# Building the constants in two groups, two fixed rows on ScalarE, and another operand order for one VectorE instruction

## The chip, the cores and the metric

One Trainium2 chip, all 8 cores. Each core runs the same program on its own 16 of the 128 batch entries. The time of a run is that of the slowest core, in microseconds (us). A profiled execution gives, for the slowest core, one row per instruction; its span is the time from the first to the last instruction. Engines are TensorE (PE in the rows; PEld is its weight load), VectorE (DVE), ScalarE (ACT), GpSimd (POOL) and SyncE (SP), which issues the loads and stores.

## The reference

`x` is (128, 120, 512), `adj` is (120, 120) and symmetric. The part that matters here is the eigenvector matrix of the normalised Laplacian:

```python
degv = A.sum(axis=0) + A.sum(axis=1) - jnp.diagonal(A)
dinv = degv ** (-0.5)
Ln = dinv[:, None] * (jnp.diag(degv) - A) * dinv[None, :]
_, U = jnp.linalg.eigh(Ln)
agg = jnp.einsum('vn,bvd->bnd', U, relu(layernorm(x)))
```

Then, for each batch entry, two dense layers, an attention block over pooled columns, a batch-norm, a product with `U` again, the residual, a second layer norm and a product with `adj * adj`. Every core computes `U` for itself and then its own 16 entries.

## The kernel before

The program is written by hand, one instruction stream per engine, and every order between engines is a semaphore: `.then_inc(sem, 1)` at the producer, `wait_ge(sem, n)` at the consumer. Within an engine, instructions run in the order of the text. N is 120.

**Constants.** GpSimd (from line 975) fills some two dozen tables: memsets first, then a wait on `const0` for the zeroed ones, then `affine_select` for the diagonals, then `iota` tables. Each of them counts on `const`, and TensorE (line 1278), VectorE (line 389), ScalarE (line 1099) and GpSimd itself (line 1017) wait for all 25. Among the tables are `ident` (the identity, used by every TensorE transpose), `hident`, `deltaI`, `refl` (nine 120-column rows of Householder work columns), `x2H` and `x2L` (121 x 2048 each, of which the last partition holds fixed values for the batches), `ident15`, `ident2`, `nlater`, `flip` and the `iota` tables for the eigenvalue search.

**Set-up.** SyncE's first load brings the reversed adjacency into `arev_s` (semaphore `adj_loaded`). TensorE transposes it (line 1280); VectorE forms row and column sums and the degree (lines 398 to 406); GpSimd raises the degree to -0.5 (line 1015, waiting for `pow_in`); VectorE and TensorE form the scaled Laplacian `A` (line 415).

**Reduction loop.** 118 steps (`for k in range(STEPS)`) bring `A` to tridiagonal form. Step k works on n = 119 - k rows. On VectorE it is `reflect(k, n)`, lines 436 to 486: a reciprocal of a dot product (line 437), the square root from ScalarE (line 1116), `u1_norm` (line 457), `U_HAT` (465), `share` (468), the new diagonal `Db[:, k + 1]` (471), the next column in `refl` (474), `scale_back` (475), `gap_` (479), `D_COL` (482) and `GAP_COL` (485). `gap_` reads the old diagonal, which TensorE transposes at line 1305 as soon as GpSimd has its column (line 1037). GpSimd's `mcol` (line 1030) waits for `GAP_COL`; TensorE transposes it (line 1286), ScalarE scales `urow_outer` and `mrow_outer` with it (lines 1105 and 1109), and GpSimd subtracts both from `A` (lines 1033 and 1039, each an n x n pass over two SBUF operands). VectorE's three-operand instructions all go through one helper and carry its line, 381.

**After the loop.** VectorE searches the eigenvalues (sweeps from line 542) with tables that GpSimd derives at lines 1019 to 1022 (`nlow`, `lam_grid`, `lam_cell`, `lam_fine`; `low_ready`, `tables_ready`). In the shade of it ScalarE, GpSimd and TensorE normalise and project the 16 entries. Then the eigenvectors, and the pipelined batches.

Of the kernel before, what the change touches and what calls it, by code (L numbers as in the profile page):

```python
# [5 lines left out]
def spectral_attention_mix(  # L6
# [52 lines left out]
    GAP_COL, D_COL, U_BESIDE, U_HAT, U_AGAIN, COLUMN_A, A_COLUMN, UNIT, ZERO = range(9)  # L59

    ctx = ExitStack()
    with ctx:
# [105 lines left out]
        Db = sb("Db", [N, N])  # L168
# [10 lines left out]
        half16 = sb("half16", [N, N], BF16)  # L179
# [45 lines left out]
        const0 = sem("const0")  # L225
# [94 lines left out]
        def column_of(k, w=1):  # L320
            return columns[:, k:k + w]
# [29 lines left out]
        CONSTS = 25  # L351
# [6 lines left out]
        def _(dve):  # L358
# [21 lines left out]
            def stt(out_, a, s_, b, op0, op1):  # L380
                return dve.scalar_tensor_tensor(out=out_, in0=a, scalar=s_, in1=b, op0=op0, op1=op1)  # L381
# [15 lines left out]

            step(dve.tensor_reduce(col(ROW_SUM), arev_s[:, :], AX.X, ALU.add))
# [16 lines left out]
            stt(A[:, :], lap[:, :], col(DEGREE_INV_ROOT), bank[1][0:N, 0:N], ALU.mult, ALU.mult).then_inc(A_ready, 1)  # L415
            dve.wait_ge(A_ready, 1)
# [7 lines left out]
            def reflect(k, n):  # L424
# [46 lines left out]
                step(stt(Db[0:n, k + 1:k + 2], inv_s, proj[:, 0:1], root, ALU.mult, ALU.mult))  # L471
# [25 lines left out]
            mark['tridiagonal'] = here()  # L497

# [475 lines left out]
        def _(pool):  # L974
            pool.memset(ones[:, :], 1.0).then_inc(const, 1)
            pool.memset(exponents[:, 0:1], 0.5).then_inc(const, 1)
            pool.memset(exponents[:, 1:2], -0.5).then_inc(const, 1)
# [6 lines left out]
            pool.memset(ident[:, :], 0.0).then_inc(const0, 1)  # L984
            pool.memset(ident15[:, :], 0.0).then_inc(const0, 1)
            for dst, value in ((hident, 0.0), (ident2, 0.0), (deltaI, 0.0), (nlater, -1.0), (flip, 0.0), (Db, 0.0)):
                pool.memset(dst[:, :], value).then_inc(const0, 1)
            pool.memset(refl[:, :, :], 0.0).then_inc(const0, 1)
            pool.memset(u1_norm[:, :, :], 0.0).then_inc(const0, 1)
            pool.memset(scale_back[:, :], 1.0).then_inc(const, 1)  # L990
            pool.wait_ge(const0, 10)

            pool.affine_select(out=ident[:, :], in_=ident[:, :], compare_op=ALU.not_equal, fill=1.0,
                               base=0, pattern=[[-1, 128]], channel_multiplier=1).then_inc(const, 1)
            pool.affine_select(out=ident15[:, :], in_=ident15[:, :], compare_op=ALU.not_equal, fill=1.5,
                               base=0, pattern=[[-1, 128]], channel_multiplier=1).then_inc(const, 1)
            for dst, value in ((hident, 0.5), (ident2, 2.0), (deltaI, DELTA), (refl[:, UNIT, :], 1.0)):
                pool.affine_select(out=dst[:, :], in_=dst[:, :], compare_op=ALU.not_equal, fill=value,
                                   base=0, pattern=[[-1, N]], channel_multiplier=1).then_inc(const, 1)
            pool.affine_select(out=refl[:, U_HAT, :], in_=refl[:, U_HAT, :], compare_op=ALU.not_equal, fill=1.0,  # L1000
                               base=-1, pattern=[[-1, N]], channel_multiplier=1).then_inc(const, 1)
            pool.affine_select(out=nlater[:, :], in_=nlater[:, :], compare_op=ALU.is_gt, fill=0.0,
                               base=0, pattern=[[-1, N]], channel_multiplier=1).then_inc(const, 1)
            pool.affine_select(out=flip[:, :], in_=flip[:, :], compare_op=ALU.not_equal, fill=1.0,
                               base=1 - N, pattern=[[1, N]], channel_multiplier=1).then_inc(const, 1)
# [5 lines left out]


            def power(dst, src, e, n, counted):
                pool.wait_ge(pow_in, n)
                pool.tensor_tensor(out=dst, in0=src, in1=exponents[0:N, e:e + 1], op=ALU.pow).then_inc(counted, 1)

            pool.wait_ge(const, CONSTS)
            power(column_of(DEGREE_INV_ROOT), column_of(DEGREE), 1, 1, powed)
            pool.tensor_tensor(out=nlow[:, :], in0=nlater[:, :], in1=hident[:, :], op=ALU.subtract).then_inc(low_ready, 1)
            pool.tensor_scalar(lam_grid[:, :], grid[0:N, :], GRID, LO, ALU.mult, ALU.add).then_inc(tables_ready, 1)  # L1020
            pool.tensor_scalar(lam_cell[:, :], fvec[0:N, :], WIDTHS[0], LO, ALU.mult, ALU.add).then_inc(tables_ready, 1)
            pool.tensor_scalar(lam_fine[:, :], fvec[0:N, :], WIDTHS[1], None, ALU.mult).then_inc(tables_ready, 1)
# [17 lines left out]
            power(column_of(BN_INV_STD), column_of(BN_VAR_EPS), 1, 2, powed)  # L1040

# [225 lines left out]
        def _(te):  # L1267
# [10 lines left out]
            te.wait_ge(const, CONSTS)  # L1278
# [30 lines left out]

            te.wait_ge(dve_steps, mark['tridiagonal'])  # L1310
# [206 lines left out]
```

## Time and profile before

| | us |
|---|---|
| median of 3 runs | 619.64 |
| lowest and highest of the runs | 619.54 and 631.73 |
| the profiled execution's own time | 619.32 |
| its span, slowest core | 617.6 |

The span is cut into 40 equal slices of 15.4 us; each digit below is the busy share of a slice in tenths, PEclk the granted TensorE clock in tenths of full speed:

```profile
PE   1898888877766655444177672760158999999993
DVE  2899999999999999998998989999946888999972
ACT  0344444444444445455386571221014588777782
POOL 7344444444444444433235220001001144455433
PEclk9999999999999999999996585555558999999996
DMA  5900000000000000000000000000000001111112
```

The first slice is the set-up, the next eighteen the reduction loop, then the eigenvalue search, and the last dozen the batches. How the rows of later sections read: in a timeline, start, duration, engine, line, operation, output and inputs, shapes, and in brackets the idle time before the instruction and what ended it. All times are in us unless marked ns.

### The profile page before, as it was taken

The numbers are of one execution on the slowest core, as the hardware profiler recorded it, in microseconds if no ns is written. First come the engines' busy times: TensorE is split into PE (matmuls) and PEld (weight loads), VectorE is DVE, ScalarE is ACT, GpSimd is POOL, SyncE is SP. The second block draws the span as 40 slices with busy tenths as digits, with TensorE's granted clock in tenths as the row PEclk, the third lists the DMA queues.
The fourth block names the chain that finished last, engine by engine and source line by source line (L and its number), as shares of the span: only waits on it lengthen the run. The fifth ranks groups of instructions, "written<-read, shape, count | busy, mean of one in ns | idle before, by whom it ended". The sixth has DMA issues, their size and how long they took to land.

```text
span 617.6 us, 10761 instructions; the slowest of 8 cores (614.3 to 617.6 us)
## 1 busy us (share of the span) xinstructions
PE 422.1 (68%) x2334; PEld 323.9 (52%) x2334; DVE 541.3 (88%) x3653; ACT 299.0 (48%) x941; POOL 227.3 (37%) x713
## 2 busy tenths in 40 slices
PE   1898888877766655444177672760158999999993
PEld 0666666555444333222176662650046888888861
DVE  2899999999999999998998989999946888999972
ACT  0344444444444445455386571221014588777782
POOL 7344444444444444433235220001001144455433
PEclk9999999999999999999996585555558999999996
DMA  5900000000000000000000000000000001111112
GB/s 99 230 2 1 2 1 1 2 1 2 1 3 1 2 2 2 1 2 1 1 2 2 1 2 0 2 1 1 0 0 2 0 2 33 33 33 33 28 39 64
DMA packets 7104, 9.69 MB, mean 16 GB/s; under 512 B 2317, under 2 KB 2949, under 8 KB 7039
## 3 DMA queue, kind: packets, MB, share of 16 engines
q1 hardware_dynamic: 7039, 9.01, 6.0%
q14 instruction: 47, 0.39, 0.2%
q8 instruction: 18, 0.29, 0.2%
HBM read 5.07 MB, written 3.93 MB: 15 GB/s over the span
## 4 chain that ended last, share of the span: by engine, by line
DVE 52%; PE 28%; POOL 8%; ACT 6%; issue 5%; POOLq 0%; DVEq 0%; ACTq 0%
DVE inv_pivots L552 7%; PE bank L1269 7%; DVE Qt L556 6%; PE bank L1274 4%; PE bank L1275 4%; PE bank L1276 4%; DVE reflect_cols L381 3%; PE bank L1305 3%; DVE refl L381 2%; DVE u_norm L381 2%; DVE refl L465 2%; DVE reflect_cols L450 2%; DVE reflect_cols L479 2%; DVE Db L381 2%; DVE reflect_cols L437 2%
## 5 line engine op out<-in xcount | busy, mean ns | idle before, releaser
L1121 ACT ACTIVATE refl<-refl,scale_back 118x1 f32<-118x1 f32 (+58 forms) x118 | 34.7, 294 | 105.0 <-DVE scale_back L475 105.0
L1030 POOL TENSOR_SCALAR mcol<-refl 118x1 f32<-118x1 f32 (+58 forms) x118 | 33.4, 283 | 86.6 <-DVE refl L485 86.6
L552 DVE RECIPROCAL inv_pivots<-Qt 120x14 f32<-120x14 f32 x354 | 60.9, 214 | 0.3
L1286 PE MATMUL bank<-ident,mcol 118*118 118x118 f32 (+58 forms) x118 | 38.5, 326 | 30.9 <-POOL mcol L1030 28.9
L1305 PE MATMUL bank<-ident,refl 119*119 119x119 f32 (+58 forms) x118 | 38.9, 329 | 25.5 <-POOL refl L1037 21.8
L1269 PE MATMUL bank<-refl,reflect_cols 119*119 119x2 f32 (+58 forms) x236 | 42.8, 250 | 18.6 <-DVE reflect_cols L381 12.2
L1033 POOL TENSOR_TENSOR A<-A,urow_outer 118x118 f32<-118x118 f32 (+58 forms) x118 | 36.5, 309 | 50.7 <-ACT urow_outer L1105 50.7
L1269 PEld LDWEIGHTS bank<-refl,reflect_cols 119*119 119x119 f32 (+58 forms) x236 | 32.5, 192 | 39.7 <-DVE reflect_cols L381 39.7
L556 DVE TENSOR_TENSOR Qt<-Dl,inv_pivots 120x14 f32<-120x14 f32 x354 | 49.2, 174 | 0.0
L1269 PE MATMUL bank<-refl 119*119 119x6 f32 (+58 forms) x236 | 43.4, 254 | 6.3 <-DVE refl L381 3.7
L1269 PEld LDWEIGHTS bank<-refl 119*119 119x119 f32 (+58 forms) x236 | 32.6, 192 | 25.3 <-DVE refl L381 25.2
L1116 ACT ACTIVATE reflect_cols<-reflect_cols 119x1 f32<-119x1 f32 (+58 forms) x118 | 23.9, 203 | 44.6 <-DVE reflect_cols L437 41.2
L1078 POOL TENSOR_TENSOR hpL<-hp,hpH 121x512 fp32r<-121x512 f32 x16 | 22.2, 1388 | 56.1 <-ACT hpH L1244 56.1
L1269 PE MATMUL bank<-refl,A 119*119 119x1 f32 (+58 forms) x236 | 40.5, 240 | 0.0
L1109 ACT ACTIVATE mrow_outer<-bank,refl 118x118 f32<-118x118 f32 (+58 forms) x118 | 36.1, 306 | 8.8 <-PE bank L1286 2.1
L1286 PEld LDWEIGHTS bank<-ident,mcol 118*118 118x118 f32 (+58 forms) x118 | 17.4, 147 | 40.2 <-POOL mcol L1030 38.2
L1105 ACT ACTIVATE urow_outer<-bank,mcol 118x118 f32<-118x118 f32 (+58 forms) x118 | 35.8, 303 | 4.1 <-POOL mcol L1030 0.4
L1082 POOL TENSOR_TENSOR x2L<-h,x2H 120x512 fp32r<-120x512 f32 x16 | 20.6, 1285 | 46.4 <-ACT x2H L1251 46.4
L1343 PE MATMUL bank<-signs,half 120*120 120x28 bf16 x177 | 18.5, 248 | 27.9 <-ACT signs L1159 27.9
L1269 PEld LDWEIGHTS bank<-refl,A 119*119 119x119 f32 (+58 forms) x236 | 37.2, 212 | 0.0
L1305 PEld LDWEIGHTS bank<-ident,refl 119*119 119x119 f32 (+58 forms) x118 | 17.6, 149 | 35.6 <-POOL refl L1037 35.6
L1039 POOL TENSOR_TENSOR A<-A,mrow_outer 118x118 f32<-118x118 f32 (+58 forms) x118 | 36.2, 307 | 0.2 <-ACT mrow_outer L1109 0.2
(418 smaller groups left out, 1507.4 us busy)
## 6 DMA issues: line engine op xcount, KB each, us to landing
x_all<-in_x_dram SPq DMA_DIRECT2D x4, 960.0 KB, 15.7
out_dram<-o SPq DMA_DIRECT2D x16, 240.0 KB, 2.5
w_s<-in_L_gnn_W_dram SPq DMA_DIRECT2D x2, 256.0 KB
b_s<-in_L_gnn_b_dram SPq DMA_DIRECT2D x1, 240.0 KB
wo_s<-in_L_gnn_wo_w_dram SPq DMA_DIRECT2D x1, 60.0 KB
gwb<-in_L_gnn_g_w_dram SPq DMA_DIRECT2D x1, 60.0 KB
phb<-in_L_gnn_ph_w_dram SPq DMA_DIRECT2D x1, 60.0 KB
thb<-in_L_gnn_th_w_dram SPq DMA_DIRECT2D x1, 60.0 KB
```

The lines of the kernel that those rows point to most:

```text
L381: return dve.scalar_tensor_tensor(out=out_, in0=a, scalar=s_, in1=b, op0=op0, op1=op1)
L552: step(dve.reciprocal(inv_pivots[:, s, :], Qt[:, i - 1, s, :]))
L556: step(dve.tensor_tensor(Qt[:, i, s, :], Dl[:, i, s, :], inv_pivots[:, s, :], op=ALU.subtract))
L1030: pool.tensor_scalar(mcol[0:n, :], refl[0:n, GAP_COL, n - 1:n], -0.5, refl[0:n, D_COL, n - 1:n], ALU.mult, ALU.subtract).then_inc(nm_ready, 1)
L1033: pool.tensor_tensor(out=A1[0:n, 0:n], in0=A[0:n, 0:n], in1=urow_outer[0:n, 0:n], op=ALU.subtract).then_inc(A1_ready, 1)
L1039: pool.tensor_tensor(out=A[0:n, 0:n], in0=A1[0:n, 0:n], in1=mrow_outer[0:n, 0:n], op=ALU.subtract).then_inc(A_ready, 1)
L1105: act.activation(urow_outer[0:n, 0:n], bank[6][0:n, 0:n], ACT.Copy, scale=mcol[0:n, :]).then_inc(urow_outer_ready, 1)
L1109: act.activation(mrow_outer[0:n, 0:n], bank[7][0:n, 0:n], ACT.Copy, scale=refl[0:n, U_HAT, n - 1:n]).then_inc(mrow_outer_ready, 1)
L1121: act.activation(refl[0:r, U_BESIDE, r - 1:r], refl[0:r, U_HAT, r - 1:r], ACT.Copy, scale=scale_back[0:r, k + 1:k + 2]).then_inc(beside_re ...
L1269: return te.matmul(dst, lhsT, rhs, start=True, stop=True)
L1286: te.transpose(bank[7][0:n, 0:n], mcol[0:n, :].broadcast_to([n, n]), ident[0:n, 0:n]).then_inc(mrow_done, 1)
L1305: te.transpose(bank[3][0:n, 0:n], refl[0:n, A_COLUMN, n - 2:n - 1].broadcast_to([n, n]), ident[0:n, 0:n]).then_inc(old_diagonal_done, 1)
```

## The change

The constants are made in two groups. The first, counted by `first_ready` (11), holds `ones`, `ident`, the exponents, `hident`, `deltaI`, `refl`, `Db`, `u1_norm` and `scale_back`; each `affine_select` waits only for the memsets up to its own table (`blank`). Then GpSimd takes the power. The second group, counted by `const` (14), is made behind the power and ahead of the loop; `nlow` and the three search tables are made behind the loop. The two big tables x2H and x2L are filled by ScalarE. TensorE waits for two constants and the load ahead of its first transpose, VectorE for the load, and later for `first_ready` ahead of `half16`, which moves behind `A`. The waits for `const` move behind the loop. In `reflect`, the product `inv_s * proj * root` becomes `proj * inv_s * root`: `proj` (in PSUM) is the first tensor, `inv_s` (SBUF) the per-row scalar, `root` stays the second tensor.

```diff
-            dve.wait_ge(const, CONSTS)
-            dve.wait_ge(adj_loaded, 16)
-            step(dve.tensor_copy(half16[:, :], hident[:, :]))
             step(dve.memset(zeros[:, :], 0.0))
...
+            dve.wait_ge(adj_loaded, 16)
             step(dve.tensor_reduce(col(ROW_SUM), arev_s[:, :], AX.X, ALU.add))
...
             stt(A[:, :], lap[:, :], col(DEGREE_INV_ROOT), bank[1][0:N, 0:N], ALU.mult, ALU.mult).then_inc(A_ready, 1)
+            dve.wait_ge(first_ready, FIRST_TABLES)
+            step(dve.tensor_copy(half16[:, :], hident[:, :]))
             dve.wait_ge(A_ready, 1)
...
-                step(stt(Db[0:n, k + 1:k + 2], inv_s, proj[:, 0:1], root, ALU.mult, ALU.mult))
+                step(stt(Db[0:n, k + 1:k + 2], proj[:, 0:1], inv_s, root, ALU.mult, ALU.mult))
...
+            dve.wait_ge(const, CONSTS)
             dve.wait_ge(loaded, 16 * LOADS)
...
+            pool.memset(ones[:, :], 1.0).then_inc(first_ready, 1)
+            pool.memset(ident[:, :], 0.0).then_inc(blank, 1)
+            pool.memset(hident[:, :], 0.0).then_inc(blank, 1)
+            pool.memset(deltaI[:, :], 0.0).then_inc(blank, 1)
+            pool.wait_ge(blank, 1)
+            pool.affine_select(out=ident[:, :], in_=ident[:, :], compare_op=ALU.not_equal, fill=1.0,
+                               base=0, pattern=[[-1, 128]], channel_multiplier=1).then_inc(first_ready, 1)
+            pool.memset(exponents[:, 0:1], 0.5).then_inc(first_ready, 1)
+            pool.memset(exponents[:, 1:2], -0.5).then_inc(first_ready, 1)
+            pool.memset(refl[:, :, :], 0.0).then_inc(blank, 1)
...
+            pool.memset(Db[:, :], 0.0).then_inc(first_ready, 1)
+            pool.memset(u1_norm[:, :, :], 0.0).then_inc(first_ready, 1)
+            pool.memset(scale_back[:, :], 1.0).then_inc(first_ready, 1)
...
+            pool.wait_ge(first_ready, FIRST_TABLES)
+            power(column_of(DEGREE_INV_ROOT), column_of(DEGREE), 1, 1, powed)
+
+            for dst, value in ((ident15, 0.0), (ident2, 0.0), (nlater, -1.0), (flip, 0.0)):
+                pool.memset(dst[:, :], value).then_inc(blank, 1)
             pool.memset(mixW[:, :], 1.0).then_inc(const, 1)
-            pool.memset(x2H[:, :, :].bitcast(F32), 1.0).then_inc(const, 1)
-            pool.memset(x2L[:, :, :].bitcast(F32), 0.0).then_inc(const, 1)
...
             power(column_of(BN_INV_STD), column_of(BN_VAR_EPS), 1, 2, powed)
+            pool.wait_ge(const, CONSTS)
+            pool.tensor_tensor(out=nlow[:, :], in0=nlater[:, :], in1=hident[:, :], op=ALU.subtract).then_inc(low_ready, 1)
+            pool.tensor_scalar(lam_grid[:, :], grid[0:N, :], GRID, LO, ALU.mult, ALU.add).then_inc(tables_ready, 1)
...
             act.preload_act_table(ACT.Sqrt)
-            act.wait_ge(const, CONSTS)
+            act.wait_ge(first_ready, 1)
+            act.activation(x2H[:, :, :], ones[0:NA, 0:1].unsqueeze(2).broadcast_to([NA, 4, D]), ACT.Copy).then_inc(fixed_rows, 1)
+            act.activation(x2L[:, :, :], ones[0:NA, 0:1].unsqueeze(2).broadcast_to([NA, 4, D]), ACT.Copy, scale=0.0).then_inc(fixed_rows, 1)
...
-            te.wait_ge(const, CONSTS)
+            te.wait_ge(first_ready, 2)
             te.wait_ge(adj_loaded, 16)
...
             mrow(STEPS, 1)
+            te.wait_ge(const, CONSTS)
             te.wait_ge(dve_steps, mark['tridiagonal'])
```

## Rows read from the trace of the kernel before

**Rows 1.** The chain that ended last: start, us, what.
```profile
1.19 1.75 POOL x2H L979
```

**Rows 2.** Timeline of the start, 0 to 16 us, several engines.
```profile
0.79 0.44 SPq L942 DMA_DIRECT2D arev_s<-in_adj_rev_dram  x1
...
5.84 1.00 POOL L988 MEMSET refl<- 120x1080 f32 x1
6.78 0.30 POOL L989 MEMSET u_norm<- 120x240 f32 x1
...
7.32 0.29 POOL L993 TENSOR_SCALAR_AFFINE_SELECT ident<-ident 128x128 f32<-128x128 f32 x1
...
10.21 0.46 PE L1280 MATMUL bank<-ident,arev_s 120*120 120x120 f32 x1 [10.21 <-POOL limits L1009]
...
12.27 0.63 POOL L1015 TENSOR_TENSOR columns<-columns,exponents 120x1 f32<-120x1 f32 x1 [2.11 <-DVE columns L406]
12.87 0.43 POOL L1019 TENSOR_TENSOR nlow<-nlater,hident 120x120 f32<-120x120 f32 x1
13.00 0.38 DVE L411 TENSOR_SCALAR scratch<-ident,columns 120x120 f32<-120x120 f32 x1 [0.51 <-POOL columns L1015]
...
15.69 0.17 DVE L437 RECIPROCAL reflect_cols<-bank 119x1 f32<-119x1 f32 x1 [0.18 <-PE bank L1269]
```

**Rows 3.** DMA issues: output, input, queue, count, size, us from issue to landing.
```profile
arev_s<-in_adj_rev_dram SPq DMA_DIRECT2D x1, 56.2 KB, 1.9
```

**Rows 4.** Timeline, loop step k = 7 (n = 112), second half.
```profile
36.12 0.42 POOL L1039 TENSOR_TENSOR A<-A,mrow_outer 112x112 f32<-112x112 f32 x1
36.16 0.21 DVE L381 SCALAR_TENSOR_TENSOR reflect_cols<-reflect_cols,bank 112x1 f32<-112x1 f32 x1
36.22 0.44 PE L1305 MATMUL bank<-ident,refl 112*112 112x112 f32 x1
36.30 0.26 DVE L381 SCALAR_TENSOR_TENSOR Db<-reflect_cols,bank 112x1 f32<-112x1 f32 x1
36.48 0.20 DVE L381 SCALAR_TENSOR_TENSOR refl<-refl,reflect_cols 111x1 f32<-111x1 f32 x1
36.69 0.22 DVE L479 TENSOR_SCALAR reflect_cols<-Db,bank 111x1 f32<-111x1 f32 x1
```

**Rows 5.** Timeline, the same step, GpSimd's first subtraction and u_norm.
```profile
35.42 0.42 POOL L1033 TENSOR_TENSOR A<-A,urow_outer 112x112 f32<-112x112 f32 x1 [0.47 <-ACT urow_outer L1105]
35.43 0.42 DVE L381 SCALAR_TENSOR_TENSOR u_norm<-reflect_cols,pair_scratch 112x2 f32<-112x2 f32 x1
```

**Rows 6.** The chain of 33.2 to 39 us, by line.
```profile
by line: PE bank L1269 26.1%; PE bank L1305 26.0%; PE bank L1286 15.4%; ACT mrow_outer L1109 12.5%; POOL refl L1037 10.4%; issue 9.0%; PE bank L1307 6.4%; POOLq L1035 0.9%
```

**Rows 7.** Timeline, the same step, from mcol to the old diagonal's column.
```profile
34.66 0.29 POOL L1030 TENSOR_SCALAR mcol<-refl 112x1 f32<-112x1 f32 x1 [0.76 <-DVE refl L485]
35.00 0.44 PE L1286 MATMUL bank<-ident,mcol 112*112 112x112 f32 x1
35.48 0.35 ACT L1109 ACTIVATE mrow_outer<-bank,refl 112x112 f32<-112x112 f32 x1
35.97 0.19 POOL L1037 TENSOR_TENSOR refl<-mrow_outer,A 112x1 f32<-112x1 f32 x1
```

**Rows 8.** Timeline of ScalarE, start and first batch pass.
```profile
0.79 1.28 ACT L1098 ACT_TABLE_LOAD   x1 [0.79 <-PEq L1500]
...
292.78 0.64 ACT L1137 ACTIVATE h<-x_all 120x512 f32<-120x512 f32 x1
```

**Rows 9.** Timeline of GpSimd behind the loop.
```profile
293.59 0.19 POOL L1045 TENSOR_TENSOR ln<-sums,perD 120x1 f32<-120x1 f32 x1 [1.62 <-ACT h L1137]
```

**Rows 10.** Groups by line, VectorE, 15.7 to 153 us, then 153 to 291: count, busy us, mean ns.
```profile
L381 DVE SCALAR_TENSOR_TENSOR Db<-reflect_cols,bank 119x1 f32<-119x1 f32 (+53 forms) x54 | 13.3, 247 | 0.0
...
L381 DVE SCALAR_TENSOR_TENSOR Db<-reflect_cols,bank 65x1 f32<-65x1 f32 (+31 forms) x64 | 13.4, 209 | 0.0
```

**Rows 11.** The page's head: the span over the cores.
```profile
span 617.6 us, 10761 instructions; the slowest of 8 cores (614.3 to 617.6 us)
```

More of the change, by code:

```diff
@@ L224, in spectral_attention_mix @@
         loaded = sem("loaded")
-        const0 = sem("const0")
+        blank = sem("blank")
+        first_ready = sem("first_ready")
+        fixed_rows = sem("fixed_rows")
         const = sem("const")
@@ L350, in spectral_attention_mix @@
         block = ctx.enter_context(nc.Block())
-        CONSTS = 25
+        FIRST_TABLES = 11
+        CONSTS = 14
         LOADS = 19
@@ L974, in _ @@
         def _(pool):
-            pool.memset(ones[:, :], 1.0).then_inc(const, 1)
-            pool.memset(exponents[:, 0:1], 0.5).then_inc(const, 1)
-            pool.memset(exponents[:, 1:2], -0.5).then_inc(const, 1)
+            pool.memset(ones[:, :], 1.0).then_inc(first_ready, 1)
[3 more added lines that the diff above has]
+            pool.wait_ge(blank, 1)
@@ new lines, in _ @@
+            pool.wait_ge(blank, 3)
+            pool.affine_select(out=deltaI[:, :], in_=deltaI[:, :], compare_op=ALU.not_equal, fill=DELTA,
+                               base=0, pattern=[[-1, N]], channel_multiplier=1).then_inc(first_ready, 1)
+            pool.wait_ge(blank, 4)
+            pool.affine_select(out=refl[:, UNIT, :], in_=refl[:, UNIT, :], compare_op=ALU.not_equal, fill=1.0,
+                               base=0, pattern=[[-1, N]], channel_multiplier=1).then_inc(first_ready, 1)
@@ new lines, in _, with power @@
+            pool.affine_select(out=refl[:, U_HAT, :], in_=refl[:, U_HAT, :], compare_op=ALU.not_equal, fill=1.0,
+                               base=-1, pattern=[[-1, N]], channel_multiplier=1).then_inc(first_ready, 1)
+            pool.memset(Db[:, :], 0.0).then_inc(first_ready, 1)
+            pool.memset(u1_norm[:, :, :], 0.0).then_inc(first_ready, 1)
+            pool.memset(scale_back[:, :], 1.0).then_inc(first_ready, 1)
+            def power(dst, src, e, n, counted):
+                pool.wait_ge(pow_in, n)
+                pool.tensor_tensor(out=dst, in0=src, in1=exponents[0:N, e:e + 1], op=ALU.pow).then_inc(counted, 1)
@@ L983, in _ @@
             pool.memset(perD[:, 1:2], -1.0 / D).then_inc(const, 1)
[L984 to L1005, printed above, removed]
             pool.memset(ones16[:, :], 1.0).then_inc(const, 1)
@@ L1010, in _ @@
                           allow_small_or_imprecise_dtypes=True).then_inc(const, 1)
[L1013 to L1022, printed above, removed]
+            pool.wait_ge(blank, 8)
+            pool.affine_select(out=ident15[:, :], in_=ident15[:, :], compare_op=ALU.not_equal, fill=1.5,
+                               base=0, pattern=[[-1, 128]], channel_multiplier=1).then_inc(const, 1)
+            pool.affine_select(out=ident2[:, :], in_=ident2[:, :], compare_op=ALU.not_equal, fill=2.0,
+                               base=0, pattern=[[-1, N]], channel_multiplier=1).then_inc(const, 1)
+            pool.affine_select(out=nlater[:, :], in_=nlater[:, :], compare_op=ALU.is_gt, fill=0.0,
+                               base=0, pattern=[[-1, N]], channel_multiplier=1).then_inc(const, 1)
+            pool.affine_select(out=flip[:, :], in_=flip[:, :], compare_op=ALU.not_equal, fill=1.0,
+                               base=1 - N, pattern=[[1, N]], channel_multiplier=1).then_inc(const, 1)
             pool.wait_ge(A_ready, 1)
@@ L1040, in _ @@
             power(column_of(BN_INV_STD), column_of(BN_VAR_EPS), 1, 2, powed)
+            pool.wait_ge(const, CONSTS)
+            pool.tensor_tensor(out=nlow[:, :], in0=nlater[:, :], in1=hident[:, :], op=ALU.subtract).then_inc(low_ready, 1)
+            pool.tensor_scalar(lam_grid[:, :], grid[0:N, :], GRID, LO, ALU.mult, ALU.add).then_inc(tables_ready, 1)
+            pool.tensor_scalar(lam_cell[:, :], fvec[0:N, :], WIDTHS[0], LO, ALU.mult, ALU.add).then_inc(tables_ready, 1)
+            pool.tensor_scalar(lam_fine[:, :], fvec[0:N, :], WIDTHS[1], None, ALU.mult).then_inc(tables_ready, 1)
             def mean(t, s):
```

3 lines of the change are left out of this document (added).

## The prediction, written before the changed kernel ran

> **What bounds the kernel now.** I read the page's slices first, then the chain of work that ended last, then the timeline of the start, then one step of the reduction loop.
>
> The chain opens on GpSimd: an early piece is the memset of x2H, 1.75 us [rows 1], and x2L's, of the same size, stands behind it. Nothing else computes meanwhile. TensorE's first transpose (L1280) stands still for 10.21 us and is released by `limits`, the last constant GpSimd writes [rows 2]. It is not released by the data: the adjacency load is issued at 0.79 us and lands 1.9 us later [rows 2, 3], so at about 2.7 us. So 7.5 us of the start are spent waiting for constants, most of which the set-up does not read.
>
> From there the chain runs through VectorE's set-up, GpSimd's power at 12.27 us, and into the loop, whose first instruction is the reciprocal at 15.69 us [rows 2]. The loop's 118 steps follow, then the eigenvalue search and the batches.
>
> Inside a step the reader should look at two things.
>
> First, stalls of VectorE. Line 381 is the helper for three-operand instructions. `share` at 36.16 takes 0.21, though GpSimd's 112x112 subtraction into A began at 36.12; its tensor inputs are one of SBUF and one of PSUM. `Db` at 36.30 takes 0.26, and the next instruction follows 0.18 later, where `Db` itself followed `share` by 0.14, the usual 0.13 to 0.14 [rows 4]. Its tensor inputs, `inv_s` and `root`, both lie in SBUF; only its per-row scalar lies in PSUM. `u_norm`, again two SBUF inputs, begins 0.01 us after GpSimd's A1 subtraction and takes 0.42 [rows 5]. So VectorE instructions with two SBUF tensors stall against GpSimd's large subtractions, and one with a PSUM tensor did not.
>
> Second, what the step waits for. The chain of 33.2 to 39 us, two steps, names TensorE, ScalarE and GpSimd lines but no VectorE line [rows 6]. In the step of that timeline the transpose L1305 begins at 36.22 and lasts 0.44, to 36.66; `gap_` (L479), which waits for it, begins at 36.69, that is 0.03 later [rows 4]. Behind `gap_` come the two instructions that release `mcol`, and `mcol` ends at 34.95, L1286 begins at 35.00 and lasts to 35.44, `mrow_outer` begins at 35.48 and ends at 35.83, and the column for L1305 follows at 35.97 [rows 7]. That is a closed circle, and each joint has little slack; `Db` and `refl` are not in it.
>
> **The change, part by part.**
>
> *Start.* The two memsets of x2H and x2L leave GpSimd, and 14 other constants, `mixW`, `eps` and `ident15` among them, move behind the power. What stays in front of it is: the memset of refl 0.94 (from 5.84 to 6.78), u_norm and scale_back with the wait behind them 0.54 (6.78 to 7.32), five selects at no more than 0.29 each, 1.45 [rows 2]; five square memsets, estimated at 0.15 each, half of u_norm's 0.30 for twice the columns [rows 2], 0.75; two columns of exponents, at most 0.1 each by the same bound, 0.2. Sum 3.9 us, so GpSimd is ready for the power at about 4.7; with 0.3 for each memset it is 5.5.
>
> The other input of the power is the degree. The transpose now needs only `ones` and `ident` and the load. Both constants stand near the head of GpSimd's queue, so the load decides: 2.7 us. From L1280's start (10.21) to the power (12.27) are 2.06 us [rows 2]; so the power can start at about 4.8. GpSimd's own 4.7 is level with it. From 12.27 to the loop's 15.69 are 3.42 us, giving 8.2. Into this stretch comes the cast `half16`, moved between A and the loop's first column. L411, a VectorE pass over 120x120, took 0.38 while `nlow` ran beside it [rows 2]; I take 0.2 for the cast, between 0 (it fits behind A) and 0.4. GpSimd's second group now runs in that stretch, where only `nlow` ran; I add 0.1, between 0 and 0.4. The loop begins at **8.5 instead of 15.69: 7.2 us gained**, with 8.2 and 9.3 (GpSimd's late bound 5.5 plus 3.42 plus 0.4) as ends: 7.5 to 6.4.
>
> *Fixed rows on ScalarE.* Two passes over 121x2048. The nearest row is a 120x512 pass at 0.64 [rows 8]; four times that is 2.6 each, the upper bound, and x2H's 1.75 on GpSimd the lower [rows 1, 8]. They start behind the table load, which ends at 2.07 [rows 8], and end between 5.6 and 7.3. Behind them on ScalarE waits the first square root, wanted at about 8.8 (loop start plus the 0.3 that a reciprocal and its hand-over take). Cost nothing; the cover is 1.5 us.
>
> *After the loop.* `nlow` (0.43) and three small table operations, each no longer than that, move behind the power BN_INV_STD; at most 1.7 us. GpSimd idles 1.62 us there before the first batch mean at 293.59 [rows 9]. Cost 0 to 0.2, taken 0.1. The added waits on `const` are long met there: nothing.
>
> *New diagonal.* `Db` gets `proj` (PSUM) as first tensor, `inv_s` as per-row scalar, `root` as second tensor: one SBUF tensor, the kind of `share`. It should no longer stall. In the first 54 steps `Db` has a mean of 247 ns, in the last 64 one of 209 [rows 10]: 54 x 0.038 = **2.1 us at most**.
>
> How much of it arrives? `refl` follows `Db` and would begin about 0.05 earlier; `Db` was held for 0.18 - 0.13 = 0.05, so GpSimd let it go at 36.35, that is 0.23 after the subtraction's start; `refl` would come at 36.30 + 0.13 = 36.43 and find the way free. But `gap_` then stands 0.03 behind L1305 as before: the saved 0.05 becomes a wait there, and the circle [rows 6, 7] keeps its length. What an earlier `refl` still moves is the start of the next step's dot products and square root, which the circle does not need. So in most of the steps that stall today the gain is given back. I take **0.3 us**, with 0 and 2.1 as the bounds.
>
> Here a rule of the Trainium skill bears on the trace. SBUF — State Buffer, section "Who interferes with whom", says a VectorE instruction with two SBUF inputs contends with a GpSimd instruction that reads SBUF, and one with at most one does not; the trace agrees on `share` and `Db`. It adds that who comes first holds the shared pair for the whole instruction. By that, `refl` (two SBUF inputs) could not start before GpSimd's record ends at 36.54, and the loop would gain nothing or lose (rival 3); today's `refl` already starts at 36.48, which speaks against it.
>
> *Sum.* 7.2 + 0.3 - 0.1 = 7.4 us. The profiled execution took 619.32; less 7.4 is 611.9. The median of the runs, 619.64, lies 0.32 above, so I predict **612.2 us**.
>
> **Rivals.**
> 1. *The diagonal pays in full.* If the hand-over of L1305 to `gap_` (0.03) is not a wait but VectorE simply arriving then, all 2.1 arrive: 610.4. For it: later in the loop VectorE is the longer way. Against it: the chain without VectorE [rows 6]. Chance 0.16.
> 2. *VectorE wins the race for the port at `u_norm`.* An earlier step start puts `u_norm` ahead of A1, which began only 0.01 before it [rows 5]. Then A1 waits for VectorE, and the circle is longer by some 0.05 in up to 30 steps: 1.5 lost, 613.7. Chance 0.07.
> 3. *The pair is held for the whole instruction.* `refl` is put off from 36.48 to 36.54, 0.06 in some 40 steps, 2.4 lost: 614.9. The mechanism is this kernel's A subtraction; the page is named above. Chance 0.03.
> 4. *The new form stalls like the old* (its second tensor is still SBUF). The loop gains nothing: 612.5. Chance 0.05.
> 5. *A slower core spread.* The profiled cores lay between 614.3 and 617.6 [rows 11] on one program. If the slowest core falls 3 us worse: 615.2. Chance 0.07.
> 6. *Slower than before: the fixed rows hold up ScalarE.* Place: the first square root. They decide from 3.4 us each (2.07 + 2 x 3.4 = 8.8), and undo the gain at 7.1 each (16.2): over 620. Against it is the 2.6 bound. Chance 0.02.
>
> **How the numbers follow.** The forecast has 0.60. Its own range is 6.4 to 9.4 us of gain, 610.2 to 613.2. The range for 8 in 10 takes in rivals 1, 2 and 4 and part of 5 and 3: 609.8 to 614.3. Two per cent is about what a measurement of this kernel can tell from no change; that is 12.4 us, below 607.2 or above 632. Faster by over 2% would need start, loop and more together: 0.04. Slower by over 2% only a far stronger form of rival 6 or something unseen: 0.03. Within 2%: 0.93.
>
> **What would show it.** L1280 should begin near 2.7, released by the load, and the loop's first reciprocal near 8.5. ScalarE's two passes should end before 7.5 and the first square root should wait for VectorE. `Db` should have one mean length, about 0.21, in early and late steps; `gap_` should stand 0.03 to 0.04 behind L1305 in the early steps; and from the first reciprocal to the end of the loop (15.69 to 291 now) should be 275 us, less 0.3. If the loop is 2 us shorter, rival 1 holds; if `refl` takes 0.05 longer, rival 3; if A1's records lengthen and L1305 comes later, rival 2. A power that starts past 5.5 us, or a load landing well after 3 us, would make the start wrong.

## The result and the profile after

The changed kernel takes **610.94 us** (median; before in the same runs 619.59): 0.9862 of before, interval 0.9848 to 0.9876. The forecast was 612.2, range 609.8 to 614.3, so it lies inside, 1.3 us below the number; 1.4% is also within the two per cent to which the forecast gave 0.93. In some runs an execution or two were about 2% longer, at a lower granted clock on one die: medians count them, ratios do not. The profiled execution took 610.88 us, 8.44 less than before's 619.32. The slices of its span, 15.2 us each, with the page's head:

```profile
span 609.1 us, 10761 instructions; the slowest of 8 cores (606.8 to 609.1 us)
...
DVE  6999999999999999998998989999936899999972
ACT  4444444444444455545485751230015578777782
POOL 5444444444444444444136210010001244455434
PEclk9999999999999999999995675555559999999996
```

Only the first slice changed much: VectorE's digit there goes from 2 to 6, GpSimd's from 7 to 5, ScalarE's from 0 to 4. The granted clock is high in the start and the loop, as before. The start of the changed kernel, in the timeline:

```profile
0.79 0.44 SPq L946 DMA_DIRECT2D arev_s<-in_adj_rev_dram  x1
...
2.08 1.91 ACT L1113 ACTIVATE x2H<-ones 121x2048 fp32r<-121x2048 f32 x1
...
2.72 0.42 PE L1295 MATMUL bank<-ident,arev_s 120*120 120x120 f32 x1 [2.72 <-DMA arev_s<-in_adj_rev_dram]
...
3.90 1.89 ACT L1114 ACTIVATE x2L<-ones 121x2048 fp32r<-121x2048 f32 x1
...
4.12 0.26 POOL L1002 MEMSET scale_back<- 120x119 f32 x1
...
4.79 0.63 POOL L1006 TENSOR_TENSOR columns<-columns,exponents 120x1 f32<-120x1 f32 x1 [0.41 <-DVE columns L407]
...
7.10 0.22 DVE L418 CAST half<-hident 120x120 bf16<-120x120 f32 x1
...
8.24 0.17 DVE L440 RECIPROCAL reflect_cols<-bank 119x1 f32<-119x1 f32 x1 [0.18 <-PE bank L1284]
...
8.44 0.20 ACT L1131 ACTIVATE reflect_cols<-reflect_cols 119x1 f32<-119x1 f32 x1 [2.65 <-DVE reflect_cols L440]
```

Against [rows 2]: the first transpose begins at 2.72 instead of 10.21 and is now released by the load; the power at 4.79 waits 0.41 for VectorE, not for constants; the loop's first reciprocal comes at 8.24 instead of 15.69. ScalarE's passes of 1.9 us end at 5.79, and the first square root then finds ScalarE idle for 2.65.

The end of the loop is the copy of the reflectors; of before, then of after:

```profile
289.55 0.20 DVE L491 COPY V<-refl 120x118 f32<-120x118 f32 x1
```

```profile
280.90 0.20 DVE L494 COPY V<-refl 120x118 f32<-120x118 f32 x1
```

So the loop (first reciprocal to this copy) went from 289.55 - 15.69 = 273.86 to 280.90 - 8.24 = 272.66: 1.20 shorter. What follows went from 617.6 - 289.55 = 328.05 to 609.1 - 280.90 = 328.20. The account is 7.45 + 1.20 - 0.15 = 8.5 us, and 8.44 is there.

VectorE's groups by line (count, busy us, mean ns, idle before). First before, 15.7 to 153 us, beside [rows 10]; then after, 8 to 140; then after, 141 to 281:

```profile
L381 DVE SCALAR_TENSOR_TENSOR u_norm<-reflect_cols,pair_scratch 119x2 f32<-119x2 f32 (+54 forms) x55 | 20.0, 363 | 0.0
L479 DVE TENSOR_SCALAR reflect_cols<-Db,bank 118x1 f32<-118x1 f32 (+53 forms) x54 | 11.6, 214 | 0.3
L381 DVE SCALAR_TENSOR_TENSOR refl<-refl,reflect_cols 118x1 f32<-118x1 f32 (+53 forms) x54 | 11.4, 211 | 0.0
L460 DVE TENSOR_TENSOR reflect_cols<-deltaI,reflect_cols 118x1 f32<-118x1 f32 (+54 forms) x55 | 8.0, 146 | 0.0
```

```profile
L384 DVE SCALAR_TENSOR_TENSOR u_norm<-reflect_cols,pair_scratch 119x2 f32<-119x2 f32 (+52 forms) x53 | 13.2, 248 | 0.0
L384 DVE SCALAR_TENSOR_TENSOR refl<-refl,reflect_cols 118x1 f32<-118x1 f32 (+51 forms) x52 | 12.9, 249 | 0.0
L463 DVE TENSOR_TENSOR reflect_cols<-deltaI,reflect_cols 118x1 f32<-118x1 f32 (+52 forms) x53 | 12.2, 230 | 0.0
L482 DVE TENSOR_SCALAR reflect_cols<-Db,bank 118x1 f32<-118x1 f32 (+51 forms) x52 | 11.3, 216 | 4.8 <-PE bank L1320 0.6
...
L384 DVE SCALAR_TENSOR_TENSOR Db<-bank,reflect_cols 119x1 f32<-119x1 f32 (+51 forms) x52 | 10.8, 208 | 0.0
```

```profile
L384 DVE SCALAR_TENSOR_TENSOR Db<-bank,reflect_cols 66x1 f32<-66x1 f32 (+32 forms) x65 | 13.1, 201 | 0.0
```

`Db` fell from 247 to 208 ns early, and from 209 to 201 late. But the stalls did not leave: `u_norm` lost 115 ns, the guarded column (L460, now L463) gained 84, `refl` gained 38, and `gap_` (L479, now L482) now waits. One step of after, k = 9:

```profile
33.11 0.21 DVE L384 SCALAR_TENSOR_TENSOR u_norm<-reflect_cols,pair_scratch 110x2 f32<-110x2 f32 x1
33.22 0.42 POOL L1041 TENSOR_TENSOR A<-A,urow_outer 110x110 f32<-110x110 f32 x1 [0.47 <-ACT urow_outer L1120]
33.23 0.41 DVE L463 TENSOR_TENSOR reflect_cols<-deltaI,reflect_cols 109x1 f32<-109x1 f32 x1
...
33.94 0.41 POOL L1047 TENSOR_TENSOR A<-A,mrow_outer 110x110 f32<-110x110 f32 x1
33.97 0.21 DVE L384 SCALAR_TENSOR_TENSOR Db<-bank,reflect_cols 110x1 f32<-110x1 f32 x1
...
34.03 0.43 PE L1320 MATMUL bank<-ident,refl 110*110 110x110 f32 x1 [0.26 <-POOL refl L1045]
...
34.10 0.27 DVE L384 SCALAR_TENSOR_TENSOR refl<-refl,reflect_cols 109x1 f32<-109x1 f32 x1
...
34.29 0.15 DVE L478 TENSOR_TENSOR scale_back<-reflect_cols 110x1 f32<-110x1 f32 x1
...
34.50 0.22 DVE L482 TENSOR_SCALAR reflect_cols<-Db,bank 109x1 f32<-109x1 f32 x1
```

Here `u_norm` (0.21) slips in ahead of GpSimd's A1 subtraction, and the guarded column, the next instruction with two SBUF inputs, takes the stall (0.41). `Db` at 33.97 no longer stalls; `refl` behind it does, by 0.06 (it holds VectorE 0.19, to 34.29). `gap_` begins at 34.50, 0.04 behind the end of the old diagonal's transpose (34.03 + 0.43). Held for those 0.06, `refl` went on at 34.16, 0.22 after GpSimd's subtraction began at 33.94, and did not wait for the end of that record at 34.35. The Trainium skill (SBUF — State Buffer, section "SBUF: two separate sides") lets whichever starts first, a VectorE instruction with two SBUF inputs or a GpSimd one that reads SBUF, hold the shared pair for the whole instruction; this trace differs, 0.22 of the record's 0.41 us. The Trainium skill (SBUF — State Buffer, section "Who interferes with whom") says that a VectorE instruction with at most one SBUF input, outside the two-port modes, does not contend; the trace agrees, by `Db`'s 0.21 beside the same subtraction.

### The profile page after: what moved, and what is told of

Same layout as the page of the kernel before. It is cut to its first block, busy times and chain, and to the rows that moved or that the text cites. A ratio compares the mean times of both kernels' runs of the same rounds, so it can differ in the third digit from the quotient of the medians.

```text
span 609.1 us, 10761 instructions; the slowest of 8 cores (606.8 to 609.1 us)
## 1 busy us (share of the span) xinstructions
PE 414.1 (68%) x2334; PEld 322.5 (53%) x2334; DVE 540.8 (89%) x3653; ACT 307.1 (50%) x943; POOL 224.7 (37%) x711
## 4 chain that ended last, share of the span: by engine, by line
DVE 48%; PE 28%; POOL 9%; ACT 7%; issue 6%; POOLq 0%; DMA 0%; DVEq 0%; ACTq 0%
DVE inv_pivots L556 7%; DVE Qt L560 6%; PE bank L1284 5%; PE bank L1320 4%; PE bank L1289 4%; PE bank L1291 3%; PE bank L1290 3%; DVE reflect_cols L482 3%; DVE refl L384 3%; POOL mcol L1038 3%; PE bank L1301 3%; DVE reflect_cols L384 2%; POOL refl L1045 2%; ACT mrow_outer L1124 2%; POOL A L1041 2%
## 5 line engine op out<-in xcount | busy, mean ns | idle before, releaser
L1284 PE MATMUL bank<-refl 119*119 119x6 f32 (+58 forms) x236 | 41.8, 248 | 5.5 <-DVE refl L384 3.2
```

The lines of the kernel that those rows point to most:

```text
L1284: return te.matmul(dst, lhsT, rhs, start=True, stop=True)
```

## The experiments

The theory after the result: a loop step has **two closing paths of nearly equal length**. One is the circle of [rows 7], by way of the old diagonal's transpose to `gap_`. The other is VectorE's own chain: reciprocal, square root, `u_norm`, ..., `Db`, `refl`, TensorE's dot products, the next reciprocal. The longer one sets the step. The rival is one circle alone, as the prediction had it.

Each run beside the kernel before of the same chip job (medians 619.29 to 619.51 for e1 to e12). "First" is the loop's first reciprocal; the loop's length is that of the profiled execution, in two parts, worked out from the starts of the reciprocals:

```
run                        us      ratio [interval]         first   loop    steps 0-59  60-117
before                     619.59  1                        15.69   273.86  149.94      123.92
after                      610.94  0.9862 [0.9848, 0.9876]   8.24   272.66  149.33      123.33
e1 constants alone         612.13  0.9882 [0.9866, 0.9897]   8.29   274.05  150.14      123.91
e2 operand alone           618.22  0.9980 [0.9970, 0.9989]  15.70   272.78  149.27      123.51
e3 short transpose         610.36  0.9855 [0.9840, 0.9871]   8.25   272.29  148.83      123.46
e4 filler                  611.68  0.9876 [0.9862, 0.9890]   8.25   273.66  149.40      124.26
e5 rows on GpSimd          614.33  0.9921 [0.9906, 0.9935]  11.63   272.46  149.05      123.41
e6 short, old order        612.97  0.9901 [0.9886, 0.9916]   8.23   275.22  151.24      123.98
e7 PSUM, share changed     612.01  0.9886 [0.9870, 0.9903]   8.29   273.83  149.22      124.61
e8 short + e7              611.99  0.9885 [0.9870, 0.9900]   8.29   274.06  149.29      124.77
e9 short + PSUM            605.87  0.9781 [0.9768, 0.9794]   8.72   267.29  145.71      121.58
e10 PSUM alone             609.08  0.9835 [0.9822, 0.9849]   8.29   271.07  148.98      122.09
e11 four passes            611.66  0.9872 [0.9853, 0.9892]   8.29   273.40  149.93      123.47
e12 PSUM, old order        610.40  0.9852 [0.9835, 0.9868]   8.29   272.35  149.59      122.76
```

And the stretches of VectorE that tell the paths apart: from the start of an instruction to the start of the next, added over steps 0 to 59, us, from the timelines. The row of scale_back holds the wait for the old diagonal behind it, that of GAP_COL the wait for the next dot products; each is some 4.2 us (0.07 a step) where nothing is waited for.

```
                        before  after   e3     e6     e10    e12    e9
u_norm                  17.15   10.32  15.60  15.63   7.65   7.70   7.71
guarded column           6.62   10.50   6.81   6.74   6.91   6.82   6.88
U_HAT, wait for proj     5.10    7.36   7.30   8.36  11.64  11.75  11.58
Db                       9.95    7.74   7.74   9.46   7.72  12.10   7.73
refl                     8.04   10.10   8.07   8.02   7.35   7.55   7.32
scale_back, old diag.    6.52   13.60   4.39   4.25  20.34   7.14   5.25
GAP_COL, dots           15.41    8.92  17.93  17.92   6.15  14.95  17.69
```

**The two halves of the change.** e1 is the changed kernel with the old order:

```diff
-step(stt(Db[0:n, k + 1:k + 2], proj[:, 0:1], inv_s, root, ALU.mult, ALU.mult))
+step(stt(Db[0:n, k + 1:k + 2], inv_s, proj[:, 0:1], root, ALU.mult, ALU.mult))
```

> The changed kernel with the old operand order of Db: the constants and fixed rows alone. Theory (the start gives 7.45 us, and in the early loop steps the old diagonal, not Db, ends the step): the loop starts at 8.24 us as in the changed kernel and needs about 274.0 us from its first reciprocal to its end as before, so some 612.0 us against 619.6 before. Rival (the operand gives nothing and the loop's 1.1 us came from the earlier start): loop 272.8, 611.0 us.

e2 is the kernel before with the reverse of that edit.

> The kernel before with the new operand order alone. Theory: Db has a mean near 0.21 us in all steps, most of what it saves in the first 48 steps reappears as VectorE waiting ahead of L479 for the transposed old diagonal, and the loop is 1.0 us shorter: 618.5 us. Rival (Db's time is on the path everywhere): 2.1 us shorter, 617.5. Rival (refl inherits the stall): 619.6.

The constants alone bring the first reciprocal to 8.29 and leave the loop at 274.05; the operand order alone leaves 15.70 and shortens the loop by 1.08. The halves add up: the start is the constants', the loop is `Db`'s.

**The circle cut.** e3 transposes only the last block of up to 32 rows of the old diagonal's column, whose last column is all that `gap_` reads:

```diff
-te.transpose(bank[3][0:n, 0:n], refl[0:n, A_COLUMN, n - 2:n - 1].broadcast_to([n, n]), ident[0:n, 0:n]).then_inc(old_diagonal_done, 1)
+w = (n - 1) // 32 * 32
+te.transpose(bank[3][0:n, w:n], refl[w:n, A_COLUMN, n - 2:n - 1].broadcast_to([n - w, n]), ident[w:n, w:n]).then_inc(old_diagonal_done, 1)
```

> The changed kernel, with the transpose of the old diagonal (which VectorE waits for at L482 and of which only the last column is read) over the last 32 rows or fewer instead of all n. Theory (in steps 0 to 50 the circle mcol - transpose - ScalarE - GpSimd column - transpose - gap_ - mcol sets the length of a step): that transpose falls from 0.44 us to about 0.25, the wait ahead of L482 shrinks by 0.15 to 0.2 in some 50 steps, and the loop by 5 to 9 us: 602 to 606 us. Rival (VectorE's chain through Db and refl sets the length, the wait is only slack): under 1 us, 610 to 611.

The idea of one circle alone, with its 602 to 606 us, fell: the loop lost 0.37 us, not several, and 610.36 us lies where the rival had it. A step of e3 (k = 9) shows why:

```profile
34.06 0.42 POOL L1047 TENSOR_TENSOR A<-A,mrow_outer 110x110 f32<-110x110 f32 x1
34.08 0.41 DVE L468 TENSOR_TENSOR refl<-refl,reflect_cols 109x2 f32<-109x2 f32 x1
...
34.16 0.26 PE L1321 MATMUL bank<-ident,refl 14*110 14x14 f32 x1
...
35.50 0.17 DVE L440 RECIPROCAL reflect_cols<-bank 109x1 f32<-109x1 f32 x1 [0.23 <-PE bank L1284]
```

The transpose is done at 34.42, long before `gap_`; U_HAT takes a stall instead, and the next reciprocal waits for the dot products: the wait moved. From after to e3, the stretch that holds the old diagonal fell from 13.60 to 4.39 us, and that of the dots rose from 8.92 to 17.93.

e6 is e3 with the old order of `Db`.

> The short transpose of the run before (only the last block of up to 32 rows of the old diagonal's column is transposed) with the old operand order of the new diagonal. Theory of two nearly equal paths (the circle over the old diagonal, and VectorE's own chain): with the circle cut, VectorE's chain sets the step, so the stall of the new diagonal, 0.04 to 0.05 us in up to 40 or 50 steps, is paid: loop 273.5 to 274.3, 611.5 to 612.4 us. Rival (the circle alone sets the step): the stall is hidden again, 610.4.

With the circle cut, the old order costs 2.93 us of loop (275.22 against 272.29), more than expected: `Db`'s stretch is 1.7 longer and U_HAT's 1.1. Where VectorE's chain closes the step, its stalls are paid.

**A filler on VectorE.** e4 puts a one-column memset between `Db` and `refl`:

```diff
+step(dve.memset(bridge[0:n, :], 0.0))
```

> The changed kernel with one more VectorE instruction per step, a memset of one column, between Db and refl; it costs a slot of about 0.06 us. Theory: in steps 0 to 48 it is taken from the wait ahead of L482 (0.13 to 0.24 us there) and costs nothing; from about step 55, where that wait is gone, it costs its slot, some 60 x 0.06 = 3.6 us: 614.5. Rival (VectorE's chain sets every step): 118 x 0.06 = 7 us, 618. Rival (the circle sets every step): 611.

The early steps take it for nothing (149.40 against 149.33), the late ones pay 0.93, that is 0.016 in each of 58. The split is the theory's, but the dose was much smaller than meant: the total lies 2.8 below the 614.5 expected and near the 611 of the rival of one circle, so this run is weak evidence by itself.

**VectorE's stalls cut.** e7 keeps in PSUM some operands, so that fewer VectorE instructions read two tensors from SBUF (`bank[4]` holds a copy of `deltaI`, and the reciprocal that makes `inv_u1` and `inv_norm` writes to `bank[5]`):

```diff
-pre, am = pair_scratch[0:n, :], refl[0:r, COLUMN_A, n - 1:n]
+am = refl[0:r, COLUMN_A, n - 1:n]
+pre, inv_u1, inv_norm, guard = bank[5][0:n, 0:2], bank[5][0:n, 2:3], bank[5][0:n, 3:4], bank[5][0:n, 4:5]
...
-dve.tensor_tensor(guard[0:r], deltaI[0:r, r - 1:r], vcol[0:r], op=ALU.subtract)
+dve.tensor_tensor(guard[0:r], bank[4][0:r, r - 1:r], vcol[0:r], op=ALU.subtract)
...
-stt(share, inv_norm, proj[:, 0:1], proj[:, 1:2], ALU.mult, ALU.add)
+dve.tensor_scalar(share, inv_norm, proj[:, 0:1], proj[:, 1:2], ALU.mult, ALU.add)
```

> The changed kernel with the small operands of u_norm, of the guarded column, of U_HAT and of the next column (pair_scratch, deltaI, the two inverse norms, the guard) kept in PSUM, so that no VectorE instruction beside GpSimd's subtractions reads two tensors from SBUF; share becomes a tensor_scalar; nothing else is changed and all is still computed. Theory of two paths: in the early steps the circle over the old diagonal still binds, so the 5 to 7 us of stalls of u_norm and the guarded column turn into a longer wait ahead of gap_, and the loop stays within 272.0 to 273.3 (after: 272.7); 610.3 to 611.6 us. Rival (VectorE's stalls are on the path): up to 5.7 us shorter, 605.

e8 adds the short transpose of e3.

> Both cuts together: the short transpose of the old diagonal and the operands in PSUM. Theory of two paths: neither cut alone shortened or will shorten the loop by much, both together shorten it by 3 to 7 us, to 266 to 269.5; 604 to 607.5 us. Rival (a third path, over GpSimd's two subtractions and ScalarE's two scalings, is as long as the two): less than 1 us shorter than the short transpose alone, 609.5 to 610.4.

e7 lies 0.4 us above its range, e8 4.5 above. e8's groups (8 to 140 us) name the reason: `share` in its new form.

```profile
L473 DVE TENSOR_SCALAR reflect_cols<-bank 119x1 f32<-119x1 f32 (+51 forms) x52 | 14.8, 285 | 2.5
```

It took 285 ns where the three-operand form takes 213 in after, and from its start to `Db`'s went 23.9 us over 118 steps instead of 15.5 in e3: 8.4 us that the experiment itself added to VectorE's chain. (The form and the place of `inv_norm` changed together; no run parts the two.) The late steps of e7 and e8 became longer (124.6 and 124.8 against 123.3). So both say little of the theory, and two runs without that form followed, with `inv_u1` and `inv_norm` back in SBUF: e9 with the short transpose, e10 with the full one.

> The short transpose of the old diagonal with pair_scratch, deltaI and the guard in PSUM, but with the inverse norms back in SBUF and share back in its three-operand form. In the run before, share as a tensor_scalar with two per-row operands took 0.28 us instead of 0.21, and from its start to the new diagonal's start 23.9 us over the 118 steps instead of 15.5. Theory of two paths: without those 8.4 us that run's loop of 274.1 becomes 265.7, less whatever U_HAT stalls (at most 0.25 in a few of the early steps): 265.7 to 267.5; 603.5 to 605.5 us. Rival (a third path is as long, and share's form cost nothing on the path): above 609.5.

> The changed kernel with the full transpose of the old diagonal, and only pair_scratch, deltaI and the guard moved to PSUM; share keeps its form. Theory of two paths: in the first 60 steps the circle over the old diagonal sets the pace, so that those steps keep their 149.3 us to within 0.5, VectorE waits longer ahead of gap_, and only the later steps can gain; loop 271.3 to 272.8, 609.6 to 611.1 us. Rival (VectorE's stalls set the pace alone): first 60 steps shorter by 3 us or more, below 608.5.

```profile
L484 DVE TENSOR_SCALAR reflect_cols<-Db,bank 118x1 f32<-118x1 f32 (+51 forms) x52 | 11.2, 216 | 8.3 <-PE bank L1322 5.1
```

The row is e10's `gap_`, 8 to 140 us. Without its stalls VectorE only waits longer for the old diagonal and for `proj` (U_HAT's row, 11.64 against 7.36 in after), and the first 60 steps keep their length (148.98 against 149.33); the late steps gain 1.24. The run is 0.5 us below its range, its loop 0.2. e9's groups over the same window:

```profile
L384 DVE SCALAR_TENSOR_TENSOR u_norm<-reflect_cols,bank 119x2 f32<-119x2 f32 (+53 forms) x54 | 11.3, 210 | 0.0
...
L484 DVE TENSOR_SCALAR reflect_cols<-Db,bank 118x1 f32<-118x1 f32 (+52 forms) x53 | 11.3, 213 | 0.1
...
L442 DVE RECIPROCAL reflect_cols<-bank 119x1 f32<-119x1 f32 (+53 forms) x54 | 8.9, 166 | 8.5 <-PE bank L1286 5.7
```

Neither `u_norm`'s stall nor the wait ahead of `gap_` is left; VectorE now waits for TensorE's dot products (8.5 us). Short transpose alone: 0.37 off the loop; stalls alone: 1.59; both: 5.37. In the first 60 steps alone it is 0.50, 0.35 and 3.62. That is how two paths of like length behave, and **605.87 us** is faster than both kernels. The loop of 267.29 is within its range; the time is 0.4 above, and in the profiled execution the load of the slowest core landed late (2.4 us after its issue; 1.8 in after), which put the first reciprocal at 8.72, where the other seven cores have 8.25 to 8.36:

```profile
arev_s<-in_adj_rev_dram SPq DMA_DIRECT2D x1, 56.2 KB, 2.4
```

e12 is e10 with the old order of `Db`: the circle binds alone there.

> The run with pair_scratch, deltaI and the guard in PSUM and the full transpose of the old diagonal, now with the old operand order of the new diagonal. There VectorE waits 8.3 us ahead of gap_ in the early steps, so the circle over the old diagonal binds alone. Theory of two paths: the stall of the new diagonal, 2.2 us over the first 60 steps, is hidden by that wait (up to 0.4 paid), and only the 0.5 of the last 58 steps is paid: loop 271.4 to 272.0, 609.4 to 610.1 us. Rival (the stall is paid step by step wherever it happens): loop 273.8, 611.8 us.

```profile
L384 DVE SCALAR_TENSOR_TENSOR Db<-reflect_cols,bank 119x1 f32<-119x1 f32 (+51 forms) x52 | 14.4, 277 | 0.0
L484 DVE TENSOR_SCALAR reflect_cols<-Db,bank 118x1 f32<-118x1 f32 (+51 forms) x52 | 11.3, 216 | 0.5 <-PE bank L1322 0.2
```

With `u_norm`'s stall gone, `Db`'s is larger (277 ns): 12.10 - 7.72 = 4.4 us in the early steps, of which 0.61 is paid (149.59 against 148.98), as the wait ahead of `gap_` shrinks from 8.3 to 0.5. The late steps pay 0.67. Both are above the 0.4 and 0.5 expected, and the run lies 0.3 above its range, 1.4 below its rival. In all 1.28 of loop, against 2.93 where the circle is cut (e6): the same edit, priced by the path beside it.

**The start.** e5 puts the two big memsets back on GpSimd, ahead of the power, and drops ScalarE's passes:

```diff
+pool.memset(x2H[:, :, :].bitcast(F32), 1.0).then_inc(fixed_rows, 1)
+pool.memset(x2L[:, :, :].bitcast(F32), 0.0).then_inc(fixed_rows, 1)
```

> The changed kernel, but the two big fixed tables x2H and x2L are memset by GpSimd again, at the end of the first group and ahead of the power; ScalarE's two passes are gone. Theory (the start is bound by what GpSimd must fill before the power): two memsets of 1.75 us each, less the little that the power waited for the degree, delay the power from 4.79 to about 8.0 and the loop's first reciprocal from 8.24 to about 11.4; the loop keeps 272.7; 614.0 us (+3.1). Rival (the order of TensorE's first transpose behind two constants is what gains, the size of the first group does not matter): 611.0.

```profile
1.73 1.80 POOL L987 MEMSET x2H<- 121x2048 f32 x1
...
3.99 2.32 DVE L405 TENSOR_SCALAR sym_adj<-sym_adj 120x120 f32<-120x120 f32 x1
...
7.84 0.55 POOL L1008 TENSOR_TENSOR columns<-columns,exponents 120x1 f32<-120x1 f32 x1
...
8.51 0.81 DVE L412 TENSOR_SCALAR scratch<-ident,columns 120x120 f32<-120x120 f32 x1 [1.41 <-POOL columns L1008]
```

The power comes at 7.84, 3.05 us later than in after, the first reciprocal 3.39 later, and the span ends 3.1 later (612.2 against 609.1). The two memsets fill 3.5 us (1.73 to 5.21), of which the 0.41 that the power had waited for VectorE was free: in this change what GpSimd fills ahead of the power is paid. The rest of the 3.39 is L412, 0.81 long where after has 0.39. L405, which took 0.36 in after, is 2.32 long beside GpSimd's memsets; that is hidden, since the power waits for GpSimd.

e11 gives ScalarE two more passes of that size ahead of its two, into a spare table, to measure the cover:

```diff
+act.activation(cover[:, 0:4, :], ones[0:NA, 0:1].unsqueeze(2).broadcast_to([NA, 4, D]), ACT.Copy)
+act.activation(cover[:, 4:8, :], ones[0:NA, 0:1].unsqueeze(2).broadcast_to([NA, 4, D]), ACT.Copy, scale=0.0)
```

> The changed kernel with two further ScalarE passes of 121x2048 (into a spare table that nothing reads) ahead of the two that fill the fixed rows. It measures the cover of the two passes: they ended at 5.79 us and the first square root began at 8.44, 2.65 us later, released by VectorE. Two more at 1.9 each end at 9.6, so the first square root is 1.15 late and the whole run with it: 612.1 us. Rival (the first step has slack of its own there, or the passes slow each other's neighbours): 610.9 for full cover, above 613 for interference with the set-up.

```profile
7.49 1.89 ACT L1117 ACTIVATE x2L<-ones 121x2048 fp32r<-121x2048 f32 x1
...
9.29 0.19 ACT L1134 ACTIVATE reflect_cols<-reflect_cols 119x1 f32<-119x1 f32 x1
```

The square root came 0.85 late and the end of the span 0.7 (609.8 against 609.1), a little under the 1.15 expected. So the two passes are free, and ScalarE would start to cost some 2.7 us later: rival 6 has its place and its price.

## Why the prediction was right, and where it missed

- **Start.** Predicted 8.5 for the first reciprocal, measured 8.24. GpSimd's first group ended at 4.38 (estimate 4.7), the power began at 4.79 (4.8), released by VectorE. The 0.1 for GpSimd's work beside VectorE and 0.2 for the cast were put on the path, but from the power to the reciprocal it took 3.45, against 3.42 before: the cast's 0.22 lies behind `A` beside TensorE's corner product. The term was 7.2 and is 7.45.
- **Fixed rows.** Free, as said; they end at 5.79, inside the 5.6 to 7.3. e11 shows the cover.
- **After the loop.** 0.1 predicted, 0.15 found, which is within what the runs differ there: 327.9 us in e2, where nothing moved behind the loop, and also in e6, where it did.
- **The new diagonal: the mis-sized term.** It gave 0.3 us of loop and was worth 1.2. "In most of the steps that stall today the gain is given back" held in part only: the early 60 steps gave 0.6. Three readings failed. First, the circle was taken as the only path because the chain of two steps named no VectorE line [rows 6]. The table of stretches shows the kernel before waiting for dot products in GAP_COL's row (15.41 us, where 6.15 remains in e10). In the odd steps from 3 to 39 the stretch ahead of `gap_` was 0.07 to 0.08 us, against 0.13 to 0.18 in the even ones from 2 on: in the odd steps `gap_` came as soon as VectorE was free, so VectorE's chain set it there and not the transpose. With the full transpose the circle leaves at most 149.94 - 148.98 = 1.0 us to be had there, and the change got 0.6 of it. Second, the late steps were priced at nothing, since 209 ns was read as `Db`'s unstalled length [rows 10]. It was not: after has 201, and over 58 late steps, where VectorE's chain binds (e4), start to start from `Db` to `refl` fell by 0.51 us (7.98 to 7.47). Those steps became 0.59 shorter. Third, the chain of [rows 6] is not the circle of [rows 7]: that circle needs `gap_` (L479) and `mcol` (L1030), and the chain names neither, but lines that follow one another on TensorE: L1305, L1307, the dot products and the product behind them (L1269), L1286. In that step the product ended at 35.00, when L1286 began, and `mcol` at 34.95:

```profile
34.49 0.51 PE L1269 MATMUL bank<-refl,A 112*112 112x1 f32 x2
```

So TensorE's own order, whose dot products wait for VectorE's `refl`, was as long as the circle there. In e10 `mcol` led (at k = 9 it ended at 32.78, the product at 32.68), which is the circle; in e9 the product did (32.65 against 32.49). How much of e9's gain came from TensorE's order is not shown, as the short transpose shortens both.
- **"`refl` would ... find the way free"** was wrong in the odd steps from 3 to 53, and from step 20 to 46 in the even ones too: its mean went from 211 to 249 ns, and its stretch took back 2.1 of `Db`'s 2.2 us. This is rival 3's stall, cut short at 0.22 instead of the whole instruction, and hidden behind the wait for the old diagonal.
- **Rival 1** (all 2.1 arrives) is true only with the circle cut (e6, where 2.9 do). **Rival 2's** race did flip: `u_norm` goes ahead of A1 in the odd steps from 3 on, and from step 20 to 55 in all. Its price did not come: the early steps got shorter, not 1.5 longer. **Rival 4** falls with 208 ns. **Rival 5**: the cores lie between 606.8 and 609.1, a narrower spread than before.
- **The forecast's own range**, 6.4 to 9.4 us of gain, is not the sum of the terms' ends, which gives 6.2 (6.4 + 0 - 0.2) to 9.6 (7.5 + 2.1 - 0); nothing hung on it.

That the likeliest number was near came from the start, 7.45 of 8.44 us; the loop's term was four times too small. Of the 1.1 us by which the gain was put too low (7.4 against 8.5), the loop makes 0.9 and the start 0.25.

## What to carry to other kernels

Before pricing a saved stall, look for the second path: follow every wait of the step, in odd and even steps apart, as a chain of one pair of steps shows only the path that closed those. Cutting one of two paths of like length gives a fraction (here 0.4 and 1.6 us), cutting both gave 5.4. And order constants by who needs them first: what a slow engine fills ahead of the first dependent instruction is paid, here some 3.1 of 3.5 us.

## What the runs showed of the hardware

- The stall against GpSimd's subtraction belongs to no one instruction: it sat on `u_norm` and `Db` before, on `u_norm`, the guarded column and `refl` after, on `u_norm` and U_HAT in e3, on `Db` in e12 (277 ns in the mean). Moving operands to PSUM ended it for each instruction so changed (`u_norm` 343 ns in e3, 210 in e9).
- A VectorE instruction so held goes on some 0.22 us after GpSimd's 110x110 subtraction began, not at the end of its 0.41 us record (`refl` in after, k = 9).
- `share` as a `tensor_scalar` with two per-row operands, all from PSUM, took 285 ns (e8) against 213 with three operands and `inv_norm` in SBUF (after), and its follower came 0.07 us later.
- An extra one-column memset on VectorE cost only 0.016 us a step in the late steps (e4).
- A VectorE `tensor_scalar` over 120x120 f32 (L404 in before, L405 in e5) took 0.22 us in before with GpSimd idle and 2.32 us in e5 beside GpSimd's memsets of x2L and `refl`, from 3.99 to 6.31; the second of these ran to 6.24.
